# Mixer sum moved into TensorE's accumulation, and dense tokens routed first, in a fused AdaLN, state-space and mixture-of-experts layer

## The edit

TensorE now starts `project_y` with two products of 512 columns into the same bank, one of a row of ones with the gated bias and one of the identity with the residual, and adds the C and D products to them. The second statistics are read from that PSUM bank; ScalarE copies it into `x_sb` (`keep_x1`). VectorE's `add_mixer` and GpSimd's `add_bias` go. Groups 0 and 1 have banks of their own (2 and 6), groups 2 and 3 share bank 2. The gate of the mixer is computed apart from that of the ffn, which comes later. All five stage lists are reordered: groups 0 and 1 go through mixer, second normalisation and router ahead of the mixer products of groups 2 and 3, and GpSimd's first split of weights comes later.

```diff
+        B_Y = [2, 6, 2, 2]
-            def add_bias(g):
-                if g == 0:
-                    pool.wait_ge(mixer_weights, 3)
-                pool.wait_ge(xn_ready[0], g + 1)
-                pool.tensor_tensor(x_sb[:, tiles(g), :], x_sb[:, tiles(g), :],
-                                   bias_g[:, :].rearrange("p (a h) -> p a h", a=1).to_broadcast((P, GT, H)),
-                                   ALU.add).then_inc(xbias_ready, 1)
...
@@ GpSimd
-                    (inv_std_1, 0), (inv_std_1, 1), (inv_std_1, 2), (first_split, None), (add_bias, 0),
-                    (inv_std_1, 3), (add_bias, 1), (add_bias, 2), (inv_std_2, 0), (add_bias, 3),
-                    (inv_std_2, 1), (input_hi, 0), (inv_std_2, 2), (input_hi, 1), (input_lo, 0),
+                    (inv_std_1, 0), (inv_std_1, 1), (inv_std_1, 2), (inv_std_1, 3), (inv_std_2, 0), (inv_std_2, 1),
+                    (first_split, None), (input_hi, 0), (input_hi, 1), (input_lo, 0), (inv_std_2, 2),
                     (input_lo, 1), (second_lo, None), (inv_std_2, 3), (rank_consts, None), (column_signs, None)):
@@ ScalarE
+            def keep_x1(g):
+                act.wait_ge(bn_done[1], g + 1)
+                act.activation(x_sb[:, tiles(g), :], ps[:, B_Y[g], :].rearrange("p (q h) -> p q h", q=GT), ACT.Copy
+                               ).then_inc(x1_ready, 1)
-                    (bias_hi, None), (modulate_1, 0), (scale_bu, 0), (modulate_1, 1), (scale_bu, 1),
-                    (modulate_1, 2), (scale_bu, 2), (normalise_2, 0), (modulate_1, 3), (modulate_2, 0),
-                    (normalise_2, 1), (scale_bu, 3), (router_probs, 0), (modulate_2, 1), (normalise_2, 2),
-                    (second_hi, None), (combine_weights, 0), (router_probs, 1), (modulate_2, 2), (keep_combT_a, 0),
-                    (keep_combT_b, 0), (normalise_2, 3), (router_probs, 2), (modulate_2, 3), (shared_sigmoid, None),
-                    (combine_weights, 1), (router_probs, 3), (keep_combT_a, 1), (keep_combT_b, 1),
-                    (silu_table, None)):
+                    (bias_hi, None), (modulate_1, 0), (modulate_1, 1), (scale_bu, 0), (scale_bu, 1),
+                    (keep_x1, 0), (keep_x1, 1), (modulate_1, 2), (normalise_2, 0), (modulate_2, 0),
+                    (scale_bu, 2), (normalise_2, 1), (router_probs, 0), (modulate_1, 3), (modulate_2, 1),
+                    (scale_bu, 3), (second_hi, None), (router_probs, 1), (combine_weights, 0), (keep_x1, 2),
+                    (keep_x1, 3), (keep_combT_a, 0), (keep_combT_b, 0), (normalise_2, 2), (modulate_2, 2),
+                    (combine_weights, 1), (router_probs, 2), (keep_combT_a, 1), (keep_combT_b, 1), (normalise_2, 3),
+                    (modulate_2, 3), (shared_sigmoid, None), (router_probs, 3), (silu_table, None)):
@@ VectorE
-                    last = dve.bn_stats(bn[:, n, t, :], x_sb[:, t, :])
+                    q = t - g * GT
+                    src = x_sb[:, t, :] if n == 0 else ps[:, B_Y[g], q * P:(q + 1) * P]
+                    last = dve.bn_stats(bn[:, n, t, :], src)
...
-            def add_mixer(g):
-                dve.wait_ge(y_done, g + 1)
-                dve.wait_ge(xbias_ready, g + 1)
-                dve.tensor_tensor(x_sb[:, tiles(g), :], ps[:, B_Y, :].rearrange("p (q h) -> p q h", q=GT),
-                                  x_sb[:, tiles(g), :], ALU.add).then_inc(x1_ready, 1)
-                    (modulation_1, None), (stats_1, 2), (normalise_1, 1), (modulation, None),
-                    (mixer_gate, None), (scan, 0), (normalise_1, 2), (stats_1, 3), (add_mixer, 0),
-                    (scan, 1), (stats_2, 0), (normalise_1, 3), (scan, 2), (add_mixer, 1), (stats_2, 1),
-                    (bias_lo, None), (add_mixer, 2), (stats_2, 2), (scan, 3), (top_eight, 0), (select, 0),
-                    (add_mixer, 3), (stats_2, 3), (top_eight, 1), (select, 1), (top_eight, 2), (shared_gate, None),
-                    (top_eight, 3), (mark, 2), (mark, 3), (first_lo, 0), (offsets, None), (first_gate, 1),
+                    (modulation_1, None), (normalise_1, 1), (modulation, None), (mixer_gate, None), (stats_1, 2),
+                    (scan, 0), (stats_1, 3), (scan, 1), (normalise_1, 2), (bias_lo, None), (stats_2, 0),
+                    (normalise_1, 3), (stats_2, 1), (scan, 2), (top_eight, 0), (select, 0), (scan, 3),
+                    (stats_2, 2), (top_eight, 1), (select, 1), (stats_2, 3), (ffn_gate, None), (top_eight, 2),
+                    (shared_gate, None), (top_eight, 3), (mark, 2), (mark, 3), (first_lo, 0), (offsets, None), (first_gate, 1),
@@ TensorE
             def project_y(g):
                 if g == 0:
-                    pe.wait_ge(mixer_weights, 2)
+                    pe.wait_ge(mixer_weights, 3)
+                elif g == 1:
+                    pe.wait_ge(mod_1_ready, 1)
                 else:
-                    pe.wait_ge(x1_ready, g)
+                    pe.wait_ge(x1_ready, g if g == 3 else 1)
+                pe.matmul(ps[:, B_Y[g], :], ones[0:1, :],
+                          bias_g[0:1, :].rearrange("p (a h) -> p a h", a=1).to_broadcast((1, GT, H)),
+                          start=True, stop=False)
+                pe.matmul(ps[:, B_Y[g], :], ident[:, :], x_sb[:, tiles(g), :].rearrange("p q h -> p (q h)"),
+                          start=False, stop=False)
                 pe.wait_ge(states_ready, g + 1)
                 for q in range(GT):
...
-                    (modulation, None), (turn_1, 0), (project_b, 0), (turn_1, 1), (project_b, 1),
-                    (project_y, 0), (turn_1, 2), (project_b, 2), (project_y, 1), (turn_1, 3),
-                    (project_y, 2), (turn_2, 0), (project_b, 3), (route, 0), (turn_2, 1), (project_y, 3),
-                    (route, 1), (turn_2, 2), (turn_combine, 0), (route, 2), (first_inner, 0), (turn_2, 3),
-                    (route, 3), (turn_combine, 1), (first_inner, 1), (first_inner, 2), (count, None)):
+                    (modulation, None), (turn_1, 0), (turn_1, 1), (project_b, 0), (project_b, 1), (project_y, 0),
+                    (project_y, 1), (turn_1, 2), (turn_2, 0), (project_b, 2), (route, 0), (turn_1, 3),
+                    (project_b, 3), (turn_2, 1), (route, 1), (project_y, 2), (turn_combine, 0), (project_y, 3),
+                    (turn_2, 2), (route, 2), (turn_combine, 1), (first_inner, 0), (turn_2, 3), (route, 3),
+                    (first_inner, 1), (first_inner, 2), (count, None)):
```

More of the change, by code:

```diff
@@ L309, in slot @@
             return ps[:, 2 * z:2 * z + 2, :]
-        B_XT, B_BU, B_Y, B_H2T, B_LOGIT, B_MOD_1, B_MOD = 0, 1, 2, 3, 4, 6, 7
+        B_XT, B_BU, B_H2T, B_LOGIT, B_MOD_1, B_MOD = 0, 1, 3, 4, 6, 7
+        B_Y = [2, 6, 2, 2]
         B_COMBT = [6, 6]
@@ L366, in adaln_layer @@
         y_done = sem("y_done")
-        xbias_ready = sem("xbias_ready")
         x1_ready = sem("x1_ready")
@@ L978, in ln_stats @@
                 else:
-                    dve.wait_ge(x1_ready, g + 1)
+                    dve.wait_ge(y_done, g + 1)
                 for t in range(g * GT, (g + 1) * GT):
-                    last = dve.bn_stats(bn[:, n, t, :], x_sb[:, t, :])
+                    q = t - g * GT
+                    src = x_sb[:, t, :] if n == 0 else ps[:, B_Y[g], q * P:(q + 1) * P]
+                    last = dve.bn_stats(bn[:, n, t, :], src)
                 last.then_inc(bn_done[n], 1)
@@ L1028, in modulation, with gate_of, ffn_gate @@
                                   ).then_inc(mod_ready, 1)
+            def gate_of(m, c, done):
+                dve.scalar_tensor_tensor(out=mod_abs[:, c], in0=m, scalar=-1.0, in1=mod[:, c],
+                                         op0=ALU.mult, op1=ALU.max).then_inc(mod_read, 1)
+                dve.tensor_scalar(mod_sgn[:, c], m, 0.0, 2.0, ALU.is_ge, ALU.mult).then_inc(mod_read, 1)
+                dve.wait_ge(mod_read, done + 1)
+                dve.tensor_scalar(mod_mag[:, c], mod_abs[:, c], GATE_FLOOR, None, ALU.max).then_inc(mod_read, 1)
+                dve.wait_ge(mod_read, done + 3)
+                dve.scalar_tensor_tensor(out=mod_gate[:, c], in0=mod_sgn[:, c], scalar=-1.0,
+                                         in1=mod_mag[:, c], op0=ALU.add, op1=ALU.mult).then_inc(mod_read, 1)
+            def ffn_gate():
+                gate_of(mod[:, H:M_ALL], slice(H, M_ALL), 4)
             def mixer_gate():
-                m = ps[:, B_MOD, 0:M_ALL]
                 dve.wait_ge(mod_ready, 1)
[L1034 to L1041, removed]
+                gate_of(ps[:, B_MOD, 0:H], slice(0, H), 0)
                 dve.wait_ge(rows_loaded, 16)
@@ L1470, in project_y @@
                     cols = slice(g * BANK + q * P, g * BANK + (q + 1) * P)
-                    dst = ps[:, B_Y, q * P:(q + 1) * P]
-                    pe.matmul(dst, hT[:, cols], wd_g[:, :], start=True, stop=False)
-                    last = pe.matmul(dst, stT[:, cols], wc_g[:, :], start=False, stop=True)
+                    dst = ps[:, B_Y[g], q * P:(q + 1) * P]
```

(3 more changed lines are left out.)

## The computation

```python
x = L0_attn_u                                   # (1, 2048, 128), fp32
sa, ca, ga, sb, cb, gb = six rows of silu(c) @ wmod
ga = (2 * (ga >= 0) - 1) * jnp.maximum(jnp.abs(ga), 0.25)    # gb alike
h = _layernorm(x, axis=-1) * (1 + ca) + sa
# mixer: Bu = (h W_B' + b_B) dt; s_t = A_bar s_(t-1) + Bu_t
#        y = s W_C' + b_C + h W_D' + b_D
x = x + ga * y
h = _layernorm(x, axis=-1) * (1 + cb) + sb
# ffn: probs = sigmoid(h router' + expert_bias); 8 largest of 160, normalised, x 2.5
#      sum over the chosen experts of w_e (silu(h gate_e') down_e') + shared expert
x = x + gb * ffn(h)
```

## Where the time went without the edit

| | |
|---|---|
| time, median of 3 runs | 449.26 us (448.44 to 450.97) |
| profiled execution's own time | 449.0 us |
| span of its trace | 447.3 us |
| PE / DVE / ACT / POOL busy | 369.0 / 338.3 / 275.4 / 228.7 us (83 / 76 / 62 / 51%) |
| mean granted TensorE clock | 0.961 |

### Its profile

One profiled execution on the slowest core, in us unless ns is written; L12 is line 12 of the kernel. 1 busy time (PEld: TensorE's weight loads), 2 busy tenths in 40 slices (PEclk: granted clock), 3 DMA queues, 4 the chain that ended last, 5 costly groups with the idle time before them and its releaser, 6 DMA issues.

```text
span 447.3 us, 6422 instructions
## 1 busy us (share of the span) xinstructions
PE 369.0 (83%) x1875; PEld 300.2 (67%) x1875; DVE 338.3 (76%) x716; ACT 275.4 (62%) x387; POOL 228.7 (51%) x251
## 2 busy tenths in 40 slices
PE   6676877999999999973797675776999999999882
PEld 5355665888888777753787665676867777676662
DVE  4998869888888999926795466434378988898885
ACT  4238934877877777851563344234477988888781
POOL 2689218887887878892000000000055888888850
PEclk9999999999999999996998899779899999999997
DMA  7700186999998778922478898997769999988862
GB/s 230 302 0 1 52 226 190 262 265 279 281 263 231 215 211 224 311 80 83 136 233 237 244 257 239 258 287 201 232 157 228 212 213 214 201 210 199 179 155 71
DMA packets 66673, 90.23 MB, mean 202 GB/s; under 512 B 8274, under 2 KB 47378, under 8 KB 66644
## 3 DMA queue, kind: packets, MB, share of 16 engines
q1 hardware_dynamic: 62404, 81.49, 67.6%
q0 software_dynamic: 4096, 8.40, 7.8%
q10 hardware_dynamic: 144, 0.00, 0.0%
HBM read 74.52 MB, written 15.34 MB: 201 GB/s over the span
## 4 chain that ended last, share of the span: by engine, by line
PE 30%; POOL 21%; DVE 14%; DMA 12%; SPq 9%; issue 8%; ACT 5%; POOLq 0%; DVEq 0%; ACTq 0%
POOL arena L725 11%; PE ps L1542 10%; PE ps L1555 6%; POOL w_lo L687 5%; PE ps L1688 4%; PE ps L1705 4%; SPq L535 4%; DVE ps L1103 4%; PE ps L1564 3%; DMA arena<-experts 3%; DVE g_lo L1109 3%; DMA arena<-combine_scratch 2%; DMA x_sb<-x 2%; DMA h2T<-combine_scratch 2%; DVE arena L1067 1%
## 5 line engine op out<-in xcount | busy, mean ns | idle before, releaser
L725 POOL DMA_INDIRECT arena<-expert_rows,y_idx x64 | 64.1, 1002 | 139.2 <-DMA expert_rows<-proj_sb 121.3
L846 ACT ACTIVATE ps<-ps 128x1024 f32<-128x1024 f32 x80 | 80.7, 1009 | 35.9 <-PE ps L1542 34.3
L1109 DVE TENSOR_TENSOR g_lo<-ps,g_hi 128x1024 fp32r<-128x1024 f32 x81 | 98.3, 1214 | 1.5 <-ACT g_hi L859 1.5
L859 ACT ACTIVATE g_hi<-ps 128x1024 fp32r<-128x1024 f32 x81 | 82.6, 1019 | 11.6 <-DVE ps L1103 11.6
L717 POOL DMA_INDIRECT dispatched<-xn,row_idx x64 | 61.9, 968 | 35.2 <-DVE row_idx L1166 18.2
L1103 DVE TENSOR_TENSOR ps<-ps,arena 128x1024 f32<-128x1024 f32 x44 | 54.2, 1231 | 14.8 <-ACT ps L846 12.2
L1542 PE MATMUL ps<-h_hi,w_hi 128*128 128x512 f32 x162 | 53.3, 410 | 7.6 <-DVE g_lo L1109 6.6
L687 POOL TENSOR_TENSOR w_lo<-w_raw,w_hi 128x384 fp32r<-128x384 f32 x52 | 52.8, 1036 | 12.4 <-ACT w_hi L876 12.2
L1555 PE MATMUL ps<-g_hi,w_hi 128*128 128x512 f32 x162 | 51.0, 396 | 5.5 <-ACT g_hi L859 5.5
L1564 PE MATMUL ps<-g_lo,w_hi 128*128 128x512 f32 x162 | 51.2, 398 | 0.7 <-DVE g_lo L1109 0.7
L1542 PE MATMUL ps<-h_hi,w_lo 128*128 128x512 f32 x162 | 51.1, 396 | 0.0
(11 more groups left out here) (213 smaller groups left out, 635.0 us busy)
## 6 DMA issues: line engine op xcount, KB each, us to landing
arena<-combine_scratch SPq DMA_DIRECT2D x88, 256.0 KB, 4.4
w_raw<-experts SPq DMA_DIRECT2D x35, 384.0 KB, 6.2
h2T<-combine_scratch SPq DMA_DIRECT2D x48, 256.0 KB, 4.9
arena<-experts SPq DMA_DIRECT2D x64, 128.0 KB, 3.0
xn<-combine_scratch SPq DMA_DIRECT2D x24, 256.0 KB
expert_rows<-work SPq DMA_DIRECT2D x18, 256.0 KB, 3.6
expert_rows<-wmod_sb SPq DMA_DIRECT2D x9, 256.0 KB, 5.5
expert_rows<-proj_sb SPq DMA_DIRECT2D x9, 256.0 KB, 3.0
```

What stands on the lines that cost most here:

```text
L725: pool.indirect_dma_start(out=y_back(n, n + 1), out_offset=None, in_=y_rows[:, :], in_offset=bass.IndirectOffsetOnAxis(ap=y_idx[:, q, k:k ...
L846: act.activation(slot(z), slot(z), ACT.Silu).then_inc(silu_done, 1)
L859: act.activation(g_hi[:, k % RING, :].rearrange("p (b n) -> p b n", b=2), slot(z), ACT.Copy).then_inc(hi_ready, 1)
L1109: dve.tensor_tensor(g_lo[:, k % RING, :].rearrange("p (b n) -> p b n", b=2), slot(z), g_hi[:, k % RING, :].bitcast(F32).rearrange("p (b n) ...
```

## Expected

VectorE's way to the late groups' masks was taken to bound the first 75 us; plus 5 for group 3's product, plus 5 to its sigmoid, less 3.6 of waits and 0.6 of work gave plus 6 us: 455.0 us, range 448.0 to 460.0.

## Timing with the edit

The edit cost 2.5% of the run time.

The changed kernel took 460.61 us (median of 10 runs, 459.77 to 466.78) beside 449.76 us (446.40 to 455.46) for the kernel before: a ratio of 1.025, 95% interval 1.0218 to 1.0282. It is slower by about 11 us; 6 were forecast. Ratios leave disturbed executions out, so they can differ from the quotient of two medians.

What follows compares the result with a forecast made beforehand.

Steps and rivals of the forecast that it cites:

- What bounds the kernel where the change acts: First 75 us: VectorE sets the end, almost without pause until the last two groups' masks at 54.5 us; everything behind shifts.
- VectorE's waits of 1.31 us for ScalarE's copy and 2.29 us for the combine rows go: VectorE after the last masks: both waits, 3.6 us, should go, as dense groups' combine rows leave earlier relative to the masks.
- Group 3's product ready near 47 us, 5 us later than before: TensorE's mixer products behind group 1's routing: group 3's ready near 47 us, against its addition's former start at 41.81 us.
- the terms 38, 3.7, 1.6 and 3.7 us: Group 1's routing ends near 38 us; group 2's product 3.7, statistics and copy freeing the bank 1.6, group 3's product 3.7.
- some waiting: Term without a size of its own in the sum that put group 3's mixer product ready near 47 us.
- From there 14 us instead of 9.2 us to group 3's sigmoid, another 5 us: ScalarE's late-group copies, two normalisations, combine weights and sigmoids, plus TensorE waits: 14 us, not 9.2 us, so plus 5.
- 0.6 us for shorter VectorE work: Saving on VectorE in the first 75 us from shorter work, 0.6 us, subtracted from the forecast loss.
- The way to the other side: VectorE, freed of additions and GpSimd's interference, starts groups sooner, waits of 3.6 us go: about 445 us; 0.20 for faster.

Runs made afterwards that it cites:

- the run with both repairs: Changed kernel with group 2 normalised ahead of the copy of group 3's sum and TensorE's two long pauses filled with unread products: 457.75 us, ratio 1.0119.

## Afterwards

### Why the direction was right and the size was not

The main cause of the loss is that groups 2 and 3 go through mixer, normalisation and router later, and that nothing downstream hides it: the ranks of these groups open the PSUM banks for the dense down products. In the traces the first ranks were read 16.4 us later (80.00 us, not 63.59 us), and the 383.6 us behind that read did not change. The runs divide these 16.4 us as follows. Each size is from one trace, and the last two overlap:

- **The order of the lists: 5.3 us.** With the new order and the old sum (GpSimd adds the bias, VectorE the product) the read came at 68.92 us, and the kernel took 0.7% longer, with an interval that still touches no change.
- **The sum in TensorE: 5.2 us.** With the old order and the new sum the read came at 68.80 us, and the kernel took 0.8% longer, with an interval that just leaves out no change. Each group's mixer product has two more products of 512 columns ahead of it, 2.0 us at the full clock and 3.9 us for group 0, where TensorE's products take twice their later duration.
- **The place of one copy: 3.3 to 5.5 us, only when both are combined.** ScalarE's copy of group 3's sum waits for VectorE's statistics and stood ahead of group 2's normalisation, whose inputs were there at about 50.4 us and which began at 55.49 us. With the copy behind that normalisation, the stretch from the statistics of group 3 to the masks fell from 21.34 to 15.81 us, the value of the new order alone (15.85 us), and the first ranks were read 4.6 us earlier. That trace is of a long execution (465.4 us; two others took 455.1 and 457.6 us). Where unread products already filled TensorE's pauses, moving the copy as well took the read from 75.54 to 72.23 us, 3.3 us.
- **TensorE's low clock, which runs through the other parts.** The changed kernel idles TensorE from 29 to 32.4 us and from 53 to 57.2 us, and behind these pauses the granted clock is 0.51 and 0.50, that is 1.2 GHz. The kernel before has the full clock from 23 to 80 us. With unread products in the two pauses the head became 4.1 us shorter although TensorE did more. The Trainium skill, in "TensorE: Matmul & The Clock Gate", section "What's actually happening", says that the throttled state is the default and activity releases it. By that rule, work put into a pause can keep the full clock; the trace agrees behind the first pause, where 32 to 38 us now ran at 1.00, and in part behind the second, where 57 to 63 us reached 0.72.

Point by point, as the forecast had them:

- *What bounds the kernel where the change acts: the way to the masks of the last two groups, with all behind it shifting along.* Right. VectorE itself, though, stopped being the limit: it waited 7.52 us for group 2's sigmoid.
- *VectorE's waits of 1.31 us for ScalarE's copy and 2.29 us for the combine rows go.* Right: from the masks to the first ranks it took 9.08 us before and 5.53 us after, 3.55 us less. With the old order and the new sum the wait for the combine rows stayed (2.25 us), so this came from the order.
- *Group 3's product ready near 47 us, 5 us later than before.* This step failed by its size. The product was read at 53.13 us, 11.3 us later than before. The largest part is the routing of group 1, which was put at 38 us and ended at 43.5 us. Ahead of it group 0's normalisation had begun 3.0 us after its inputs were there (30.69 us, not 27.7 us), behind ScalarE's copy of group 1's sum. TensorE idled 3.37 us over that and then ran at half clock from 32 to 38 us; with that clock at 1.00 (pauses filled) the routing ended at 41.3 us, in a trace that was 0.4 us ahead before the first pause. Neither the idle time nor what it does to the clock was on the list of costs. The rest is small: the terms 38, 3.7, 1.6 and 3.7 us already make 47.0 us, with nothing left for the "some waiting" among them, and each mixer product took 4.0 us.
- *From there 14 us instead of 9.2 us to group 3's sigmoid, another 5 us.* This too was too small: 53.13 to 70.99 us is 17.9 us, 8.6 us more than before. The work on ScalarE was counted (two sigmoids as 1.0 us, though each takes 0.7 us), but not that ScalarE would stand 5.12 us in front of the copy with ready work behind. That, and routers and transpositions at a granted clock of 0.50 to 0.72, made the difference.
- *0.6 us for shorter VectorE work.* It had no weight, as VectorE waited anyway.
- *The way to the other side, VectorE freed early and the time near 445 us.* It did not come. The freeing was real: group 2's first normalisation took 1.09 us, where it had taken 1.99 us beside GpSimd's bias addition, and the Trainium skill, in "SBUF — State Buffer", section "Terms", calls the port pair of these two engines exclusive, which fits. But the time freed turned into waits.

The three sizes add up to the loss of the traces: 11.3 + 8.6 - 3.55 is 16.4 us, where the forecast had 5 + 5 - 3.6 - 0.6, about 6 us.

What stays open: the medians lose 10.9 us (2.5%) and the profiled executions 16. Both traces of the changed kernel are of longer executions (465.4 and 466.5 us); its shorter ones, at 460 us, have no trace, and the kernel before has only one, of 449.0 us. The two traces of the changed kernel read the first ranks within 0.6 us of each other, while what follows that read varied from 381.0 to 388.2 us over all the traces, so the difference may lie behind it; this is not shown. How much of the clock loss is inside the 5.3 us of the order alone was not measured: that run also had stretches at 0.50. With the copy moved and the pauses filled 8.6 us of the 16.4 us remain. Up to 3.4 us of them can be the filling, since the unread products held TensorE until 53.20 us while group 2's normalised tokens were there at 49.02 us. The copy of group 1's sum ahead of group 0's normalisation is a further candidate that no run tested.

### What to carry to other kernels

Before moving work off a busy engine, ask what it will wait for afterwards: here VectorE was the bound, and four additions taken from it came back as waits for TensorE and ScalarE. In a list that runs in order, a cheap stage that waits for another engine costs what stands ready behind it, not its own 0.6 us; place it by when its input comes. And when a new order opens pauses in TensorE, like the 3.4 and 4.3 us here, price what follows them at the low clock. Unread products can fill such a pause, but once the pause shrinks they hold up the real work: here they delayed one transposition by up to 3.4 us.

### What the runs showed of the hardware

- The granted clock column can be late. In the changed kernel's trace it reads 1.00 from 15 to 20 us, while a product of 512 columns takes 2.07 us there and 1.13 us from 25 us on. In the run with both repairs the same durations stand beside this line:

```profile
10.00:20.00 10.00, 8.02 (x13) 2.75 (x12) 8.16 (x35) 3.19 (x5) 2.01 (x2) 0.50 0.98 379
```

  At the start of a trace the durations decide.
- A pause need not be long to cost clock: with the new order alone TensorE idled 2.26 us before 46.50 us, and two of its router products of group 2 behind it took 1.27 us together, not 0.70 us; the granted clock from 48 to 53 us was 0.50. The kernel before pauses for up to 1.85 us between 23 and 57 us, and its durations stay at the full clock's.
- A product with one row of weights (the bias) takes as long as one with 128: 1.12 and 1.13 us for 512 columns at the full clock, 2.07 and 2.08 us at half of it.
